# Fewer waits ahead of the score passes, and another order of TensorE's work in odd units

## What was changed

Ahead of the first score pass most waits are left out, and some ahead of the second score pass, the values and the chunks. In odd units TensorE takes the layer norm turn and the attended rows directly after the q chunk, and only then projection, turn of maxima and turn of the result. In even units the order stays. The helpers called are the same.

```diff
                 if is_batch(u + 2):
                     b = u + 2
-                    if u < 2:
-                        pe.wait_ge(km1_ready, 1)
-                    else:
-                        pe.wait_ge(km_ready, b // GB - 1)
-                    pe.wait_ge(both_copied, b // GB)
-                    if b // GB == 1:
-                        pe.wait_ge(fourth_keys, 2)
-                    else:
-                        pe.wait_ge(fourth_in, 5 * 16 * (b // GB - 1))
-                    pe.wait_ge(q_copied, b // GB)
-                    pe.wait_ge(max_ready, 3 * b)
-                    if k_group(u - 1) is not None:
-                        pe.wait_ge(k_copied, k_group(u - 1) - 1)
+                    if b % GB == 0:
+                        pe.wait_ge(q_copied, b // GB)
+                        if b // GB == 1:
+                            pe.wait_ge(km1_ready, 1)
+                            pe.wait_ge(both_copied, 1)
+                            pe.wait_ge(fourth_keys, 2)
+                        else:
+                            pe.wait_ge(km_ready, b // GB - 1)
+                            pe.wait_ge(fourth_in, 5 * 16 * (b // GB - 1))
+                    elif k_group(u - 1) is not None:
                         pe.wait_ge(both_copied, k_group(u - 1))
-                    if is_batch(u - 1):
+                    if q_group(u - 1) is None and k_group(u - 1) is None and is_batch(u - 1):
                         pe.wait_ge(ot_copied, u)
-                    if is_batch(u - 3):
-                        pe.wait_ge(pr_ready, u - 2)
...
-                    pe.wait_ge(qa_ready, b + 1)
-                    pe.wait_ge(ex_ready, 2 * b)
+                    if u >= B - 2:
+                        pe.wait_ge(qa_ready, b + 1)
+                    if u < 2:
+                        pe.wait_ge(ex_ready, 2 * b)
...
-                    pe.wait_ge(att_copied, 2 * (u - 1))
+                    if u > B - 2:
+                        pe.wait_ge(att_copied, 2 * (u - 1))
+                        pe.wait_ge(pr_ready, u - 2)
+
+                def turned_back():
+                    pe.wait_ge(alt_ready, 2 * u)
+                    after_exponents(u, 1)
+                    if u > B - 2:
+                        pe.wait_ge(att_copied, 2 * (u - 1))
+                    turn_back(u - 1)
+
+                if turn_group(u) is not None:
+
+                    after_exponents(u, 2)
+                    turn(turn_group(u), bank(1)[:, 0:GT], bank(2)[0:LROWS, GT:GT + GT // 2].bitcast(BF16))
+                    if is_batch(u - 1):
+                        turned_back()
+                if is_batch(u - 2):
                     after_maxima(u, 3)
-                    if u >= 3:
-                        pe.wait_ge(pr_ready, u - 2)
                     project(u - 2)
                 if is_batch(u + 2):
-                    pe.wait_ge(max_ready, 3 * (u + 3))
+                    after_maxima(u, 3)
                     turn_maxima(u + 2)
                 if is_batch(u) and u < B - 1:
                     pe.wait_ge(ot_copied, u + 1)
-                    after_exponents(u, 2)
                     turn_result(u, bank(3))
-                if is_batch(u - 1):
-                    pe.wait_ge(at_ready, u)
-                    pe.wait_ge(alt_ready, 2 * u)
-                    after_exponents(u, 1)
-                    if u >= 2:
-                        pe.wait_ge(att_copied, 2 * (u - 1))
-                    turn_back(u - 1)
-                if turn_group(u) is not None:
-                    G = turn_group(u)
-                    after_exponents(u, 1)
-                    pe.wait_ge(hl_ready, G - 1)
-                    after_exponents(u, 2)
-                    turn(G, bank(1)[:, 0:GT], bank(2)[0:LROWS, GT:GT + GT // 2].bitcast(BF16))
+                if turn_group(u) is None and is_batch(u - 1):
+                    turned_back()
                 if is_batch(u + 1):
-                    after_exponents(u, 2)
                     value_rows(u + 1)
```

More of the change, by code:

```diff
@@ L1052, in _ @@
                         pe.wait_ge(set_by_dve, 5 + VRING)
-                    pe.wait_ge(ex_ready, 2 * (u + 1))
-                    pe.wait_ge(v_copied, u + 1)
+                    if u == B - 1:
+                        pe.wait_ge(ex_ready, 2 * (u + 1))
+                        pe.wait_ge(v_copied, u + 1)
                     after_maxima(u, 1)
@@ L1058, in _ @@
                     g = k_group(u)
-                    pe.wait_ge(ht_ready, GB * (g + 1))
-                    pe.wait_ge(hl_ready, g)
+                    if u == 0:
+                        pe.wait_ge(ht_ready, GB * (g + 1))
+                        pe.wait_ge(hl_ready, g)
                     after_maxima(u, 2)
-                    pe.wait_ge(q_copied, g - 1)
                     chunk(g, C_K, bank(5)[:, 0:GT], k_done)
@@ L1067, in _ @@
                     after_maxima(u, 2)
-                    pe.wait_ge(k_copied, g - 1)
-                    pe.wait_ge(both_copied, g)
                     chunk(g, C_Q, bank(5)[:, 0:GT], q_done)
```

## What the kernel has to compute

```python
ada = silu(t_emb) @ w_ada + b_ada
shift_a, scale_a, gate_a, shift_f, scale_f, gate_f = split(ada, 6)
x = x + gate_a[:, None, :] * attn(ln(x) * (1 + scale_a) + shift_a)   # qkv, softmax(q k / 3) v, projection
h = ln(x) * (1 + scale_f) + shift_f
return x + gate_f[:, None, :] * (gelu(h @ w_fc1 + b_fc1) @ w_fc2 + b_fc2)
```

## The kernel as it stood

| | before |
|---|---|
| median of 3 runs | 161.97 us (161.7 to 162.13) |
| the profiled execution, its own time | 161.24 us |
| its span in the trace | 159.2 us |
| TensorE matmul busy | 147.6 us (93%) |
| VectorE / ScalarE / GpSimd busy | 98.0 / 91.3 / 82.7 us |
| granted TensorE clock, mean | 0.997 |
| chain of work that ended last: TensorE / GpSimd / VectorE / ScalarE | 71% / 9% / 9% / 5% |

### Profiler output for the unedited kernel

The page is one execution under the profiler, slowest core; times in us unless marked ns, Lnnn a source line. Parts: engine busy times, 40 slices in busy tenths (PEclk is TensorE's granted clock), DMA queues, the critical chain, the costliest instruction groups (busy, mean ns, idle before and its releaser), DMA issues.

```text
span 159.2 us, 5102 instructions
## 1 busy us (share of the span) xinstructions
PE 147.6 (93%) x1941; PEld 116.6 (73%) x1941; DVE 98.0 (62%) x288; ACT 91.3 (57%) x213; POOL 82.7 (52%) x236
## 2 busy tenths in 40 slices
PE   7987899999979999999999998898999999999992
PEld 2665665888758778777777776675789788889882
DVE  6598996888777758778878778732524325321003
ACT  3177948587769477458448546558634623642340
POOL 7117732806856970951962953673475774662110
PEclk9999999999999999999999999999999999999998
DMA  3891620109230147100100100000001011101111
GB/s 74 240 266 40 187 88 4 26 25 244 69 82 7 27 121 178 29 5 0 32 0 4 30 0 4 2 4 0 4 0 37 7 32 43 37 0 37 41 37 37
DMA packets 11833, 8.37 MB, mean 53 GB/s; under 512 B 1097, under 2 KB 11138, under 8 KB 11810
## 3 DMA queue, kind: packets, MB, share of 16 engines
q1 hardware_dynamic: 11810, 8.05, 18.7%
HBM read 6.23 MB, written 1.20 MB: 47 GB/s over the span
## 4 chain that ended last, share of the span: by engine, by line
PE 71%; POOL 9%; DVE 9%; ACT 5%; issue 3%; POOLq 0%; ACTq 0%; DVEq 0%
PE upper L1177 12%; PE upper L884 8%; PE lower L875 7%; PE lower L935 6%; PE upper L865 5%; PE upper L856 5%; PE upper L935 5%; PE upper L825 3%; PE lower L912 2%; PE upper L891 2%; DVE nm L696 2%; PE lower L901 2%; POOL km L364 2%; PE lower L936 2%; PE lower L848 1%
## 5 line engine op out<-in xcount | busy, mean ns | idle before, releaser
L491 ACT ACTIVATE ex<-lower 128x1024 f32<-128x1024 f32 x32 | 31.0, 1021 | 24.1 <-PE lower L875 24.1
L696 DVE TENSOR_REDUCE nm<-upper 128x4 f32<-128x512 f32 x32 | 20.6, 685 | 8.8 <-PE upper L868 8.8
L1177 PE MATMUL upper<-w,hg 128*128 128x144 f32 (+2 forms) x160 | 21.3, 286 | 0.4 <-ACT hg L592 0.4
L1177 PEld LDWEIGHTS upper<-w,hg 128*128 128x128 f32 (+2 forms) x160 | 20.2, 189 | 1.2 <-ACT hg L592 0.6
L592 ACT ACTIVATE hg<-lower 128x256 f32<-128x256 f32 (+1 forms) x23 | 8.8, 384 | 20.0 <-PE lower L936 19.8
L702 DVE TENSOR_REDUCE nm<-upper 128x8 f32<-128x1024 f32 x16 | 19.4, 1215 | 0.0
L884 PE MATMUL upper<-ex,vp 128*32 128x128 f32 x512 | 17.3, 275 | 0.3 <-DVE nm L696 0.3
L364 POOL TENSOR_TENSOR km<-kt,few 128x768 f32<-128x768 f32 x6 | 8.8, 1471 | 16.4 <-ACT kt L513 16.4
L865 PE MATMUL upper<-km,qt 32*128 32x384 f32 x128 | 14.8, 531 | 1.3 <-issue 1.0
L884 PEld LDWEIGHTS upper<-ex,vp 128*32 128x32 f32 x512 | 13.1, 109 | 2.5 <-issue 0.8
L480 ACT ACTIVATE ht<-lower,mod 128x128 f32<-128x128 f32 x32 | 12.9, 454 | 3.4 <-PE lower L851 2.8
(11 more groups left out here) (159 smaller groups left out, 333.5 us busy)
## 6 DMA issues: line engine op xcount, KB each, us to landing
gates<-gate_d SPq DMA_DIRECT2D x1, 1152.0 KB, 8.0
out_x<-yo SPq DMA_DIRECT2D x7, 144.0 KB, 1.9
gates<-gate_d SPq DMA_DIRECT2D x1, 864.0 KB, 6.2
xs<-in_x SPq DMA_DIRECT2D x4, 144.0 KB, 2.9
xs<-in_x SPq DMA_DIRECT2D x2, 288.0 KB, 5.7
bl<-left_d SPq DMA_DIRECT2D x1, 512.0 KB, 4.8
qt<-kt SPq DMA_DIRECT2D x6, 64.0 KB
k<-kt SPq DMA_DIRECT2D x24, 9.0 KB
```

The source lines that it names most:

```text
L491: nc.scalar.activation(ex[:, b % 2, 2 * i:2 * i + 2, :], lower[:, 2 * i:2 * i + 2, :], ACT.Exp, scale=SCALE).then_inc(ex_ready, 1)
L696: nc.vector.tensor_reduce(nm[:, r, TILE * j + MROW:TILE * j + MROW + 4], bank(4 + j).rearrange("p (h m) -> p h m", h=4), AX.X, ALU.max, ne ...
L1177: mm = nc.tensor.matmul(bank(6 + b)[:, 0:D], hg[0:n, g % 2, c, b * N:(b + 1) * N], w2[0:n, c, :], start=(c == 0), stop=(c == NCH - 1))
```

## Timing with the edit

Change in run time: +2.9%.

The changed kernel takes 167.12 us (median of 6 runs, 165.08 to 167.57), the kernel before 161.66 us (161.34 to 162.13, 6 runs): a ratio of 1.0293 between the means, 95% interval 1.023 to 1.0355, so slower. One run, 167.57 us, is left out of the ratio as disturbed. The other runs of the changed kernel lie at two places: 165.08 and 165.48 us, both with a mean granted TensorE clock of 1.000, and 167.12 to 167.28 us with 0.987 to 0.990. The profiled execution (167.13 us, span 164.9 us, clock 0.990) is one of the latter.

The account below looks back on a forecast made before the run. TensorE was taken to bound the kernel, waiting in odd units for GpSimd's left-feature rows. Terms: 3.0 + 0.7 - 0.5, so 3.2 us slower; predicted 165.0 us, range 163.3 to 166.6, slower 0.89.

Parts of the forecast that it names:

- TensorE is the bound, and GpSimd's rows come no earlier: Where the change acts: TensorE's matmuls run almost without idle time; GpSimd's left-feature rows, ending 80.95 us in unit 9, stay put.
- Units 3, 9 and 11 lose 0.8 to 1.0 us each: Odd units: TensorE idles until GpSimd's left-feature rows; projection, maxima, result and attended rows come behind, 0.8 to 1.0 us each.
- Unit 3 loses as much as these: Unit 3, where the wait for GpSimd already shows as 0.8 us maximum, loses as much as units 9 and 11.
- Units 5 and 7 lose 0.3 us each: Unit 5, after unit 3's delay, and unit 7 lose perhaps 0.3 us each, within the 3.0 us together.
- Turned maxima come late for the next score pass, 0.15 us in five odd units: Odd units: next score pass needs VectorE's sum of the turned maxima; perhaps 0.15 us in five units, 0.7 us.
- The dropped waits give back 0.5 us: Score passes: removed waits are mostly met long before; half the 1.0 us issue idle returns, as the sums' wait stays.

## Review

### Why the prediction was right about the direction, and where it missed

The main cause of the measured outcome: in odd units the changed order puts the left-feature transposes, which wait for GpSimd, ahead of attended rows, projection, turn of maxima and turn of the result, so TensorE idles in the time that these pieces used to fill and does them afterwards. With GpSimd's rows made earlier and nothing changed on TensorE, the changed kernel takes 160.88 us instead of 167.12 us; with only the two waiting transposes of each odd unit moved back it takes 162.26 us. Part of these differences is TensorE's clock: the two runs of the changed kernel at full clock took 165.08 and 165.48 us, and against them the differences are 4.2 to 4.6 us and 2.8 to 3.2 us.

- **The time.** 165.0 us was forecast, 163.3 to 166.6, with 0.89 for slower. It is slower; the median of 167.12 us lies 0.5 us above the range, the mean of the five runs behind the ratio, 166.4 us, and the two runs at full TensorE clock, 165.08 and 165.48 us, inside it. The terms were added loosely: three units at 0.8 to 1.0 us and two at 0.3 us make 3.0 to 3.6 us, and 3.0 was taken; 3.2 us on 161.97 us makes 165.2 us. That the runs at full clock lie so close is in part luck: losses and gains were both forecast too small. In the profiled execution the odd units lost 5.8 us, or 4.5 us with the clock dip taken off, where 3.7 us was forecast; unit 13 lost 0.5 us that no term held; and the even units won 1.0 us where the sum gave back 0.5 us.
- **TensorE is the bound, and GpSimd's rows come no earlier.** Right. GpSimd's last row in unit 9 is ready 5.42 us after the unit's start, where it was 5.21 us before, and the transposes start 0.05 us after it.
- **Units 3, 9 and 11 lose 0.8 to 1.0 us each.** The forecast let projection, maxima, result and attended rows stand behind the wait. The mechanism was right and the size too small: 9 and 11 lost 1.3 us each. In unit 9 the stretch from the left-feature transposes to the next score pass grew from 0.61 to 1.67 us: 0.87 us for the four pieces behind the wait, and 0.19 us for a later start of the score pass behind the value rows. Another 0.21 us lies ahead of the transposes: the shorter even unit brings TensorE earlier to the wait, and GpSimd, which starts from the keys, does not come earlier by as much. So part of what the dropped waits won was given back at once.
- **Unit 3 loses as much as these.** This step failed: it lost 2.3 us. TensorE worked for 0.45 us in the 2.51 us behind the q chunk, and the granted clock fell to 0.50 for the 2.65 us after it, which costs 1.3 us against the same work in unit 9. The prediction did not consider the clock. The size was too small here too: with the new order and all old waits, at full clock all through, unit 3 lost 1.3 us. Executions with a mean clock of about 0.99 take 1.9 us more than those at 1.000; whether all of that is this dip is open, since the trace shows 1.3 us for it and there is a trace of one execution only.
- **Units 5 and 7 lose 0.3 us each.** They lost 0.5 and 0.4 us. What the prediction left out is the wait for the exponents: the turn now stands directly behind the q chunk and needs the bank that the exponents are read from, so TensorE idles for 0.27 us there in each odd unit from 3 to 11, and 1.04 us in unit 13. With GpSimd's rows early this wait stays, and units 5 and 7 still take 0.3 and 0.2 us more than before.
- **Turned maxima come late for the next score pass, 0.15 us in five odd units.** Right: the trace shows 0.17 to 0.18 us of idle time for VectorE's sum behind four of the five units, which the profile did not show before; unit 3, with the clock dip, has none.
- **The dropped waits give back 0.5 us.** Too little: with them alone the kernel takes 160.58 us, 1.1 us less than the 161.68 us of before (ratio 0.9948, interval 0.992 to 0.9977). The prediction said that the wait for the sums would stay and keep half of the 1.0 us that TensorE idled ahead of score passes without a releaser in the profile. That wait stayed, and this idle time went all the same: in unit 9 the score pass started 0.37 us after VectorE's sum was ready before, and 0.14 us after it in the changed kernel; in unit 7 it followed the last value matmul at 0.56 us before and at 0.24 us after.
- **The new order alone** with all old waits takes 167.04 us, about as much as the whole change, but three of its four runs had full clock, and three of the five runs behind the ratio of the changed kernel did not. At full clock it takes 166.89 to 167.18 us and the changed kernel 165.08 and 165.48 us: the clock dip hides in the medians that the dropped waits give back about 1.7 us in the new order too.

### What to carry to other kernels

On an engine that takes its work strictly in order, put what waits for a slow neighbour last, and the work that is ready ahead of it; before moving a piece forward, look up in the trace when its input is finished, not only what it depends on. Waits that another wait covers need not be free: here leaving them out gave 1.1 us. And a change that helps and a change that hurts can come in one diff: here the waits were worth 0.5% and the order cost 3.6%, so they had to be timed one by one.

### What the runs showed of the hardware that was not expected

In the profiled execution of the changed kernel TensorE was busy for 0.45 us in 2.51 us of unit 3, with a stall of 1.8 us in it, and behind this the granted clock was 0.50 for 2.65 us in which TensorE was busy throughout, and came back to 1.00 in the score pass after that. Other executions of the same kernel had a mean clock of 1.000: 165.1 to 165.5 us at full clock, 167.1 to 167.3 us otherwise. With the new order and the old waits a stall of 1.48 us stood at the same place, and the clock of the profiled execution was 1.000 all through; one of the four executions had 0.990. In the three other kernels, with the old order, with GpSimd's rows early and with the two transposes moved back, all 30 executions had 0.997 or more. So a stall in the middle of a TensorE-bound part can cost more than its own length, and not in every execution. That the stall brought the clock down is inferred from the order of events; that the low mean clock of the executions without a trace comes from this place is not shown.

With eight waits fewer a score pass started 0.1 to 0.3 us earlier behind the last value matmul, in five odd units, though other waits cover the eight; before, no row said so but "issue". The number of waits alone does not set this: in the even units of the kernel with the new order and the old waits, seven waits stand ahead of that for VectorE's sum, and the score pass starts 0.14 to 0.15 us after the sum is ready, as in the changed kernel with three. Which of the waits cost the time stays open.
